# A token router beside an attention: nine places per batch instead of sixteen

## What was changed

A table maps the places 0 to 8 of a batch's routing to one or two of the old 14 non-empty slots, in their old order on each engine; places 9 to 15 hold no routing. The first projection of keys and its copies, which stood at the first places of step 19 (counted from 0), come after the last place of that step.

```diff
+QUICK = {0: (0, 1), 1: (2, 3), 2: (4,), 3: (6,), 4: (7,), 5: (8, 9), 6: (11,), 7: (12, 13), 8: (14, 15)}
...
-        return *batch, slot
+        return *batch, QUICK.get(slot, ())
...
     def vector(self, dve, st, s, divided):
...
-        i, u, slot = self.position(st, s)
+        i, u, slots = self.position(st, s)
+        for slot in slots:
+            self.vector_slot(dve, i, u, slot, divided)
...
     def tensor(self, pe, st, s):
-        if isinstance(st[0], int) and st == (STEPS // 4, 3) and s == 0:
+        if self.position(st, s):
+            i, u, slots = self.position(st, s)
+            for slot in slots:
+                self.tensor_slot(pe, i, u, slot)
+        if st == (STEPS // 4, 3) and s == HSTEP - 1:
             self.project_keys(pe, 0)
...
     def scalar(self, act, st, s):
-        if isinstance(st[0], int) and st == (STEPS // 4, 3) and s == 1:
-            self.copy_keys(act, 0)
...
+        if self.position(st, s):
+            i, u, slots = self.position(st, s)
+            for slot in slots:
+                self.scalar_slot(act, i, u, slot)
+        if st == (STEPS // 4, 3) and s == HSTEP - 1:
+            self.copy_keys(act, 0)
```

More of the change, by code:

```diff
@@ L957, in vector, with vector_slot @@
             return
-        i, u, slot = self.position(st, s)
+        i, u, slots = self.position(st, s)
+        for slot in slots:
+            self.vector_slot(dve, i, u, slot, divided)
+    def vector_slot(self, dve, i, u, slot, divided):
         nc, k, own = self.nc, self.k, self.own
@@ L1142, in tensor, with tensor_slot @@
     def tensor(self, pe, st, s):
-        if isinstance(st[0], int) and st == (STEPS // 4, 3) and s == 0:
+        if self.position(st, s):
[3 more added lines that the diff above has]
+        if st == (STEPS // 4, 3) and s == HSTEP - 1:
             self.project_keys(pe, 0)
-        if not self.position(st, s):
-            return
-        i, u, slot = self.position(st, s)
+    def tensor_slot(self, pe, i, u, slot):
         m = 2 * i + u
@@ L1195, in scalar, with scalar_slot @@
             act.dma_start(lists, self.blank[:].unsqueeze(1).to_broadcast([P, 8, ROW])).then_inc(self.blanked, 16)
-        if not self.position(st, s):
-            return
-        i, u, slot = self.position(st, s)
+        if self.position(st, s):
[4 more added lines that the diff above has]
+            self.copy_keys(act, 0)
+    def scalar_slot(self, act, i, u, slot):
         if slot == 4:
```

## The program it belongs to

```python
x = x + _L0_xattn_ref(_layernorm(x), ctx, ctx)
h = _layernorm(x).reshape(-1, 256)              # 2048 tokens
scores = softmax(h @ gate_w.T)                  # 64 experts
topk_w, topk_ids = top_k(scores, 8)
topk_w = topk_w / (topk_w.sum(-1, keepdims=True) + 1e-20)
...                                             # tokens sorted by expert, three ragged products, weighted sum
k = (ctx @ Wk.T)                                # keys of layer 1, needed only there
v = (ctx @ Wv.T)
```

## Baseline

| | us |
|---|---|
| time, median of 3 (lowest to highest) | 988.1 (986.87 to 988.91) |
| the profiled execution's own time | 992.57 |
| its span | 990.7 |
| TensorE busy | 810.8 |
| VectorE busy | 700.4 |
| GpSimd busy | 381.9 |

### One profiled run, no edit

How to read it: one execution, slowest core, us unless ns; L and a number is a source line. 1 busy time by engine, 2 the same in 40 slices (tenths; PEclk the granted TensorE clock), 3 DMA queues, 4 the chain that set the end, 5 groups by cost and what they waited for, 6 DMA issues and landing times. The chain is left out here.

```text
span 990.7 us, 20556 instructions
## 1 busy us (share of the span) xinstructions
PE 810.8 (82%) x6437; PEld 663.5 (67%) x6437; DVE 700.4 (71%) x2019; ACT 582.1 (59%) x1281; POOL 381.9 (39%) x397
## 2 busy tenths in 40 slices
PE   1248788888764999999999999915689999899998
PEld 0114454554553899999998989913567777678887
DVE  5746988875663778888889999835877877736533
ACT  3526655556233778888888888831255655645343
POOL 4430166667770355454554444423334500021100
PEclk9999977778896999999999999965799999999999
DMA  6697786643498768887888887755787743200001
GB/s 232 203 289 251 235 266 197 207 154 140 174 301 244 216 210 245 244 251 228 249 252 265 263 247 225 218 204 194 213 236 209 184 126 91 94 1 23 9 13 44
DMA packets 109872, 189.33 MB, mean 191 GB/s; under 512 B 18432, under 2 KB 80640, under 8 KB 107456
## 3 DMA queue, kind: packets, MB, share of 16 engines
q1 hardware_dynamic: 85808, 134.61, 46.8%
q0 software_dynamic: 15632, 41.83, 11.6%
q10 hardware_dynamic: 8320, 11.53, 3.2%
HBM read 117.52 MB, written 70.12 MB: 189 GB/s over the span
## 5 line engine op out<-in xcount | busy, mean ns | idle before, releaser
L1384 POOL DMA_INDIRECT expert_outs<-ex_result,ex_places x166 | 159.2, 959 | 184.8 <-ACT ex_result L1534 78.5
L650 ACT ACTIVATE a_probs<-a_ps 128x512 f32<-128x512 f32 (+1 forms) x256 | 133.1, 539 | 90.9 <-PE a_ps L510 52.2
L938 POOL DMA_INDIRECT expert_rows<-rt_rows,rt_idx x128 | 126.3, 986 | 112.2 <-DVE rt_rows L1038 75.0
L1431 PE MATMUL ex_ps<-ex_x_high,ex_gu_high 128*128 128x256 f32 (+10 forms) x384 | 125.9, 328 | 7.6 <-DVE ex_x_low L1595 5.9
L1433 PE MATMUL ex_ps<-ex_x_high,ex_gu_low 128*128 128x256 f32 (+10 forms) x384 | 115.7, 301 | 0.0
L1432 PE MATMUL ex_ps<-ex_x_low,ex_gu_high 128*128 128x256 f32 (+10 forms) x384 | 115.7, 301 | 0.0
L591 DVE TENSOR_REDUCE a_negmax<-a_ps 128x2 f32<-128x512 f32 x128 | 84.9, 685 | 37.0 <-PE a_ps L493 36.7
L588 DVE TENSOR_REDUCE a_blockmax<-a_ps 128x3 f32<-128x384 f32 x128 | 70.1, 552 | 40.7 <-PE a_ps L496 39.0
L1447 PE MATMUL ex_ps<-ex_down_high,ex_hidden_high 128*128 128x256 f32 x332 | 94.8, 286 | 1.0 <-ACT ex_result L1534 0.7
L1448 PE MATMUL ex_ps<-ex_down_low,ex_hidden_high 128*128 128x256 f32 x332 | 93.8, 283 | 0.0
L1449 PE MATMUL ex_ps<-ex_down_high,ex_hidden_low 128*128 128x256 f32 x332 | 93.7, 282 | 0.0
(11 more groups left out here) (321 smaller groups left out, 2255.8 us busy)
## 6 DMA issues: line engine op xcount, KB each, us to landing
w_gu<-in_w_gu_dram SPq DMA_DIRECT2D x64, 384.0 KB
rows<-expert_rows SPq DMA_DIRECT2D x121, 176.0 KB
gathered<-expert_outs SPq DMA_DIRECT2D x16, 1024.0 KB, 5.6
expert_rows<-rt_blank ACTq DMA_DIRECT2D x8, 1408.0 KB, 6.8
stacked_keys<-k_stack SPq DMA_DIRECT2D x32, 192.0 KB, 4.4
w_down<-in_w_down_dram SPq DMA_DIRECT2D x64, 96.0 KB
stacked_keys<-k_stack SPq DMA_DIRECT2D x32, 128.0 KB, 4.1
w_down<-in_w_down_dram SPq DMA_DIRECT2D x64, 64.0 KB
```

The source lines that it names most:

```text
L650: nc.scalar.activation(probs[:, s, 0:cols], ps[:, 2 + s % 2, 0:cols], ACT.Exp, scale=scale).then_inc(exped, 1)
L938: nc.gpsimd.indirect_dma_start(k.sorted, bass.IndirectOffsetOnAxis(ap=self.idx[:, 2 * m + j, s:s + 1], axis=0), self.rows[:, m % ROUTE_RIN ...
L1384: nc.gpsimd.indirect_dma_start(k.outs, bass.IndirectOffsetOnAxis(ap=places[0:n_rows, t:t + 1], axis=0), result[0:n_rows, t % R], None).the ...
L1431: pe.matmul(bank, high, x_high[:, u, c, 0:tokens], start=(c == 0), stop=False)
```

## On the chip

The edit cost 1.0% of the run time.

The changed kernel takes 998.78 us (median of 7, 993.1 to 1001.19) beside 987.09 us (median of 7, 986.06 to 992.88) for the kernel before: a ratio of 1.0104, 95% interval 1.0075 to 1.0134. It is about 10 us slower. Beside the later experiments it was timed again, at 997.54 us (median of 4) against 986.68 us: 1.0120 (1.0073 to 1.0166).

The account below looks back on a forecast made before the run. Two chains, GpSimd's scatters and TensorE, VectorE and the load queue, were taken to meet at the first expert's rows. Terms +9 +3.5 -5 made about +7 us, 6 kept: 994 us, between 983 and 1004.

Parts of the forecast that it names:

- Every batch's scatters begin 9.5 us earlier, and their queue could end 9 us earlier: GpSimd's scatters: seven places fewer at some 1.4 us each start each batch's about 9.5 us earlier, the last ending some 9 earlier.
- the other chain: TensorE, VectorE and load queue: last routing, key projections, order table at 274.82 us, three experts' weights, six key-write batches, rows.
- The hand-overs cost 1.5 us a batch, 9 us in all: Batch routing between engines: waits grow in nine places, 1.5 us more than 23.8 us a batch, 9 us for six.
- The moved projection puts the order table 3.5 us later: Last batch: first key projection, formerly during VectorE's normalising, now between ranks and counts; order table some 3.5 us later.
- Faster key writes give back 5 us: Key writes before the first expert's rows: scatters out of the way earlier quicken them, giving back perhaps 5 us.
- The rival: Routing's empty places give back all hand-over waits, scatters' 9 us show in part: about 983 us; faster given 0.27.

## Looking back

### Why the prediction was right in direction and too small

**Main cause.** The attention itself became longer, because TensorE stands without a product more often when the routing is packed into nine places. With nine places, and the first key projection left where it was, the attention took 181.6 us from its first to its last score reduction, against 174.7 and 170.1 us in two traces of the kernel before, and the kernel was 0.67% slower (991.64 against 986.68 us). In that stretch TensorE was without a product for 49.5 us, against 39.7 and 42.0 us. Four of its waits had grown beyond both traces of before: for VectorE's maxima of the scores 12.2 us (8.4 before), for the loads of the rows made from them 10.3 us (6.6 and 5.7), for the routing's normalised rows 10.1 us (8.5 and 8.4), for the routing's counts 2.3 us (none).

Packing does two things, and they were taken apart: it puts the work of two old places into one on VectorE, and it leaves fewer places between the engine that makes a value and the one that needs it. Doubling VectorE's work while every hand-over kept its old distance cost nothing that could be measured (984.35 against 986.04 us, 172.2 us of attention). Nothing doubled, with three hand-overs one place shorter, cost 0.69% (992.48 against 986.04 us). So the shorter hand-overs are the larger part, but 0.69% overstates it: that kernel was granted less clock over the whole, 0.929 on average against 0.935, and whether its order brings that about was not tested. Beside executions of the kernel before at the same clock it lost some 4 us (992.7 against 988.8 at 0.931), the nine places some 7 (993.1 against 986.3 at 0.936), an estimate from three executions each. By this estimate the rest needs both at once; how it divides over the four waits is not shown.

The second cause is the first key projection: with only it moved behind the last batch's ranks the kernel was 0.41% slower (989.37 against 986.68 us), and from the last batch's add to the order table it took 28.4 us instead of 24.7 to 24.9.

**"Every batch's scatters begin 9.5 us earlier, and their queue could end 9 us earlier": they did not.** The step was right to make the end depend on the other chain, but the gain was not there to be spent. Seven places fewer were priced at 1.4 us each; from a first batch's add to its first scatter it took 16.8 and 17.9 us in two traces after, against 21.4 us in both of before, so 3.5 to 4.6 us less. The first batch's scatters started 3.4 to 5.7 us earlier. After that the attention's slower pace ate it up: the last scatter started at 294.8 and 297.1 us in the two traces after, at 297.2 and 292.1 us before.

**"The hand-overs cost 1.5 us a batch, 9 us in all": the size was about right, the account half wrong, so the size is in part luck.** The attention took 181.0 us on average in three traces with nine places and 171.4 us in three with sixteen: 9.6 us longer, where 9 was predicted. But the prediction put ScalarE's wait for the offset beside TensorE's wait for the rows as if both counted. With the doubled work at the old distances ScalarE waited 15.3 us in the attention, more than with nine places (12.8) and before (7.8), and nothing was lost. TensorE's wait for the rows did grow, by 1.4 to 2.0 us over the whole attention. More came from waits that the prediction did not name: for the counts 2.3 to 4.7 us in three traces with nine places and none before, and for the attention's own maxima some 4 us more.

**"The moved projection puts the order table 3.5 us later": the term was mis-sized.** From the last batch's add to the order table the kernel before takes 24.9 and 24.7 us, the changed one 29.3 and 29.5 us: 4.4 to 4.8 us. In the second traces the counts' product starts 5.4 us later behind the ranks, because the projection of keys and values now stands between them, and 2.0 us of that come back behind the counts: 3.4 us, about what was predicted. The missed part is what the old place did, "for nothing" as the prediction had it. In the kernel before, the projection ran while VectorE normalised the last batch, and TensorE came to that batch's transposes and gate products at a granted clock of 1.00, 2.4 GHz: 1.73 us busy for twelve. In the changed kernel TensorE had nothing to do for over 5 us there, the granted clock fell to 0.50, 1.2 GHz, and the same twelve took 3.06 us, on the chain: the other 1.3 us. The Trainium skill, "TensorE: Matmul & The Clock Gate", Part 1, says that throttling is the default and activity releases it; this trace agrees, with 0.66 us for four transposes where work ran just ahead and 1.12 us where none did. It is the projection that does it: with nine places and the projection at its old place the four took 0.66 us, with sixteen places and the projection late 1.12 us.

**"Faster key writes give back 5 us": right in sum, half of it by another way.** From the order table to the first expert's rows it took 30.1 and 29.3 us before and 25.4 and 25.6 us after: 3.7 to 4.7 us back. The six batches of key writes took 11.6 us instead of 13.9 in the first pair of traces. The other half is a wait that shrank: before, the load queue stood for 4.5 us between the last key write and the rows; after, for 2.0 us. That the 4.5 us were for the last scatter to land is inferred: the rows came 7.7 and 7.8 us after that scatter's start in the two traces of before, and 12.6 and 14.3 us after it in the two of the changed kernel.

**The sum.** In the second pair of traces: the attention to the last add 10.8 us longer (191.8 to 202.6), the add to the order table 4.8 us longer, the table to the rows 3.7 us shorter, less 0.5 us of earlier start: 11.4 us, which is the later load of the first rows, and the span grew by 11.8. Predicted were +9, +3.5 and -5, which make 7.5, of which 6 were kept for the middle of the range; the measured ratio stands for about 10 us. The prediction came out too small because it kept less than its own sum, put the moved projection 1.3 us too low by the clock that it did not see, and hoped for more back behind the order table than came. The rival, that the empty places give all hand-over waits back and the kernel takes about 983 us, is refuted: with the nine places alone it took 991.64 us.

### What to carry to other kernels

When work is threaded into in-order engine programs, count places between the engine that makes a value and the engine that needs it, and look at the engine that sets the pace: hand-overs made shorter for TensorE cost time here, more so together with doubled work on VectorE, while that doubling alone, or a long wait on ScalarE, cost nothing that could be measured. Before an idle-looking piece of work is moved out of a gap, ask what else it did there: the projection kept TensorE's clock up for the short products behind it. And one trace of each kernel may come from opposite ends of their spreads, so take a second before reading a difference of 1% from them, and compare executions at the same granted clock.

### What the runs showed of the hardware that was not expected

Two executions of the same kernel before differ in the clock that TensorE was granted over the attention, 0.86 and 0.91, and the attention took 174.7 and 170.1 us; the routing's transposes had a median of 421 ns in the one and 273 ns in the other. Over the whole kernel, seven executions of it that were granted 0.931 took 988.8 us on average, and seven that were granted 0.936 took 986.3 us. What sets the granted clock from one execution to the next stays open.
